# Reordering the opening and the first turn of a gated block with soft experts, with two small loads moved between queues

## The edit

The table `cst`, first part (`small`), is loaded third on SyncE's queue, after x and W, instead of second on ScalarE's; the slots come fourth instead of second, and batch 0's context is second on ScalarE's queue. The slots' sum of squares comes from VectorE's batch statistics (variance and mean) instead of a ScalarE square and a VectorE reduction. The other hunks move work in the engines' lists: the context squares, the scales on GpSimd, the rounding of the slots, the first logits of batches 0 and 1, the counts and the one-hot tables.

```diff
--- before.py
+++ after.py
@@ -112,6 +112,8 @@
         slot_raw = sb("slot_raw", [P, ET, D])
         slot_n = sb("slot_n", [P, ET, D])
         slotT = sb("slotT", [P, ES])
+        slot_stats = sb("slot_stats", [P, ET // 2, 6])
+        slot_sq = sb("slot_sq", [P, ET])
         slot_ss = sb("slot_ss", [P, ET])
         slot_ms = sb("slot_ms", [P, ET])
         slot_r = sb("slot_r", [P, ET])
@@ -155,7 +157,6 @@
 
         iota = CT[0:PL, B - 1, 0, :]
         ctx_sb = CT[0:PL + 1, B - 1, 1:3, :].rearrange("p j n -> p (j n)").rearrange("p (b d) -> p b d", b=B)
-        s_sq = CT[:, B - 1, 3, :]
         ctx_sq = CT[0:PL, B - 2, 0:2, :].rearrange("p j n -> p (j n)").rearrange("p (b d) -> p b d", b=B)
 
         h = C[:].rearrange("p t q -> p (t q)").rearrange("p (u j q) -> p u j q", u=2, j=HT)
@@ -208,7 +209,8 @@
         s_Wc = sem("s_Wc")
         s_ngs = sem("s_ngs")
         s_slotss = sem("s_slotss")
-        s_ssq = sem("s_ssq")
+        s_slotst = sem("s_slotst")
+        s_slotsq = sem("s_slotsq")
         s_slotms = sem("s_slotms")
         s_slotr = sem("s_slotr")
         s_grid = sem("s_grid")
@@ -225,6 +227,7 @@
         s_sn = sem("s_sn")
         s_snhi = sem("s_snhi")
         s_snlo = sem("s_snlo")
+        s_ctxss0 = sem("s_ctxss0")
         s_ctxss = sem("s_ctxss")
         s_ctxms = sem("s_ctxms")
         s_ctxone = sem("s_ctxone")
@@ -306,8 +309,9 @@
         @block.sync
         def _(sp):
             sp.dma_start(x_sb[:, 0, :], x[0].rearrange("(p t) d -> p (t d)", t=NT)).then_inc(ld_x[0], 16)
+            sp.dma_start(W_sb[:], WT_in).then_inc(ld["W"], 16)
+            sp.dma_start(cst[:, 0:C_FIRST], small[:, 0:C_FIRST]).then_inc(ld["small"], 16)
             sp.dma_start(slot_raw[:], slot_embeds.rearrange("e s d -> (e s) d").rearrange("(j p) d -> p j d", p=P)).then_inc(ld["slots"], 16)
-            sp.dma_start(W_sb[:], WT_in).then_inc(ld["W"], 16)
             sp.dma_start(cst[:, C_FIRST:], small[:, C_FIRST:]).then_inc(ld["rest"], 16)
             sp.dma_start(ctx_sb[:, 1:, :], ctx_in[1:B].rearrange("b p d -> p b d")).then_inc(ld["ctx"], 16)
             for b in range(1, B):
@@ -390,7 +394,10 @@
                                         ALU.subtract).then_inc(w_lo_ready, 1)
 
             def ctx_scale(b0, b1_):
-                pool.wait_ge(s_ctxss, b1_)
+                if b0:
+                    pool.wait_ge(s_ctxss, b1_ - b0)
+                else:
+                    pool.wait_ge(s_ctxss0, 1)
                 nc.gpsimd.tensor_scalar(ctx_ms[:, b0:b1_], ctx_ss[:, b0:b1_], 1.0 / DG, RMS_EPS, ALU.mult, ALU.add).then_inc(s_ctxms, 1)
                 pool.wait_ge(s_ctxms, 1 if b1_ == 1 else 2)
                 pool.wait_ge(s_ctxone, 1)
@@ -405,9 +412,9 @@
 
             pool.wait_ge(ld["small"], 16)
             nc.gpsimd.tensor_tensor(gg_col[:], cols[:, V_NG:V_NG + 1], cols[:, V_SG:V_SG + 1], ALU.mult).then_inc(s_ggcol, 1)
+            scale1(0, 1)
             ctx_scale(0, 1)
             gains(0, 1)
-            scale1(0, 1)
             pool.wait_ge(s_slotms, 1)
             pow_half(slot_r[:], slot_ms[:], P, ET).then_inc(s_slotr, 1)
             pool.wait_ge(ld["slots"], 16)
@@ -423,10 +430,12 @@
             for b in range(B):
                 if b + 1 < B:
                     scale2(b + 1)
-                if b + 2 < B:
-                    scale1(b + 2, b + 3)
+                if b == 1:
+                    scale1(3, 4)
                 if b + 1 < B:
                     normalised(b + 1)
+                if b == 0:
+                    scale1(2, 3)
                 if b < B - 1:
                     shift(b, 0 if b < B - 2 else HALF)
                     if b + 2 < B:
@@ -442,12 +451,11 @@
         @block.scalar
         def _(act):
             act.dma_start(lens_i[:], lens).then_inc(ld["lens"], 16)
-            act.dma_start(cst[:, 0:C_FIRST], small[:, 0:C_FIRST]).then_inc(ld["small"], 16)
             act.dma_start(ctx_sb[:, 0, :], ctx_in[0]).then_inc(ld["ctx0"], 16)
 
             def square_ctx(b):
                 act.wait_ge(ld["ctx0"], 16)
-                nc.scalar.activation(ctx_sq[:, b, :], ctx_sb[0:PL, b, :], ACT.Square, accum_out=ctx_ss[:, b:b + 1]).then_inc(s_ctxss, 1)
+                nc.scalar.activation(ctx_sq[:, b, :], ctx_sb[0:PL, b, :], ACT.Square, accum_out=ctx_ss[:, b:b + 1]).then_inc(s_ctxss0, 1)
 
             def scaled_product(b):
 
@@ -509,13 +517,11 @@
 
             act.wait_ge(s_half, 1)
             nc.scalar.activation(gelu_try[:], half_neg[:, 0:1], ACT.Square).then_inc(s_table, 1)
-            square_ctx(0)
-            act.wait_ge(ld["slots"], 16)
-            nc.scalar.activation(s_sq, slot_raw[:].rearrange("p j d -> p (j d)"), ACT.Square).then_inc(s_ssq, 1)
             act.wait_ge(s_x0T, 1)
             nc.scalar.activation(xT[:, 0, :, :], pT[0][:].rearrange("p (t q) -> p t q", q=P), ACT.Copy).then_inc(s_xT0, 1)
             act.wait_ge(ld["small"], 16)
             nc.scalar.activation(tanh_g[:], cst[:, C_GATES:C_GATES + 2], ACT.Tanh).then_inc(s_tanh, 1)
+            square_ctx(0)
             act.wait_ge(s_Wcp, 1)
             act.wait_ge(s_tanh, 1)
             nc.scalar.activation(Wc[:], pL[0][:, 0:D], ACT.Copy, scale=tanh_g[:, 0:1]).then_inc(s_Wc, 1)
@@ -528,10 +534,10 @@
             act.wait_ge(s_ggcol, 1)
             nc.scalar.activation(slotT[:], pT[1][:], ACT.Copy, scale=gg_col[:, 0:1]).then_inc(s_slotTs, 1)
             round_x1T(0)
+            act.wait_ge(s_sn, 1)
+            nc.scalar.activation(sn_hi[:], pT[1][:], ACT.Copy, scale=-ROOT_D).then_inc(s_snhi, 1)
             for b in range(1, B):
                 patches(b)
-            act.wait_ge(s_sn, 1)
-            nc.scalar.activation(sn_hi[:], pT[1][:], ACT.Copy, scale=-ROOT_D).then_inc(s_snhi, 1)
             scaled_product(1)
             act.wait_ge(s_depp, 2)
             nc.scalar.activation(depool[:, 1:, :], pM[0:PL + 1, 0:(B - 1) * D].rearrange("p (b d) -> p b d", d=D), ACT.Copy,
@@ -719,9 +725,6 @@
             dve.wait_ge(s_bound, 1)
             nc.vector.tensor_scalar(inside[:], bound[:], 0.0, None, ALU.is_ge).then_inc(s_inside, 1)
             token_stats1(0)
-            dve.wait_ge(ld["W"], 16)
-            dve.wait_ge(ld["small"], 16)
-            nc.vector.tensor_scalar(Wg[:], W_sb[:], cols[:, V_GRES:V_GRES + 1], GAIN1, ALU.mult, ALU.mult).then_inc(s_Wg, 1)
             def repeated(b0, b1_):
 
                 dve.wait_ge(s_rows, 1)
@@ -736,34 +739,51 @@
                 dve.wait_ge(s_counts, 2 if b0 else 1)
 
             repeated(0, 1)
+            dve.wait_ge(ld["W"], 16)
+            dve.wait_ge(ld["small"], 16)
+            nc.vector.tensor_scalar(Wg[:], W_sb[:], cols[:, V_GRES:V_GRES + 1], GAIN1, ALU.mult, ALU.mult).then_inc(s_Wg, 1)
             dve.wait_ge(s_iota, 1)
             mark_begun(0)
-            dve.wait_ge(s_ssq, 1)
-            nc.vector.tensor_reduce(slot_ss[:], s_sq.rearrange("p (j d) -> p j d", j=ET), AX.X, ALU.add).then_inc(s_slotss, 1)
+
+            dve.wait_ge(ld["slots"], 16)
+            for k in range(ET // 2):
+                last = nc.vector.bn_stats(slot_stats[:, k, :], slot_raw[:, 2 * k:2 * k + 2, :].rearrange("p i d -> p d i"))
+            last.then_inc(s_slotst, 1)
+            dve.wait_ge(s_slotst, 1)
+            slot_mean = slot_stats[:].rearrange("p k (i s) -> p (k i) s", i=2)[:, :, 1]
+            slot_var = slot_stats[:].rearrange("p k (i s) -> p (k i) s", i=2)[:, :, 2]
+            nc.vector.tensor_tensor(slot_sq[:], slot_mean, slot_mean, ALU.mult).then_inc(s_slotsq, 1)
+            dve.wait_ge(s_slotsq, 1)
+            nc.vector.scalar_tensor_tensor(slot_ss[:], slot_var, 1.0 / D, slot_sq[:], ALU.mult, ALU.add).then_inc(s_slotss, 1)
             dve.wait_ge(s_slotss, 1)
-            nc.vector.tensor_scalar(slot_ms[:], slot_ss[:], NORM_FLOOR ** 2, 1.0 / D, ALU.max, ALU.mult).then_inc(s_slotms, 1)
+            nc.vector.tensor_scalar(slot_ms[:], slot_ss[:], NORM_FLOOR ** 2 / D, None, ALU.max).then_inc(s_slotms, 1)
             make_onehot(0)
             repeated(1, B)
             dve.wait_ge(ld["ctx"], 16)
-            for b in range(1, B):
+
+            def square_ctx(b):
                 nc.vector.scalar_tensor_tensor(ctx_sq[:, b, :], ctx_sb[0:PL, b, :], 1.0, ctx_sb[0:PL, b, :], ALU.mult, ALU.mult,
                                                accum_out=ctx_ss[:, b:b + 1]).then_inc(s_ctxss, 1)
+
+            square_ctx(1)
+            square_ctx(2)
             residual1(0)
             token_stats2(0)
-            mark_begun(1)
+            square_ctx(3)
             rest_x1T(0)
             token_stats1(1)
             dve.wait_ge(s_snhi, 1)
             nc.vector.scalar_tensor_tensor(sn_lo[:], pT[1][:], -ROOT_D, sn_hi[:].bitcast(F32), ALU.mult, ALU.subtract).then_inc(s_snlo, 1)
-            make_onehot(1)
-            mark_begun(2)
+            mark_begun(1)
 
             for b in range(B):
                 scaled_logits(b, 0)
+                if b < 2:
+                    make_onehot(b + 1)
```

(48 more changed lines are left out.)

## The program it belongs to

```python
def rmsnorm(x, g, eps=RMS_EPS):
    return x * rsqrt(mean(square(x)) + eps) * g
def xattn(embeds, patch_embeds, patch_lens, W_in, b_in, g_res, g_init):
    h = einsum('bld,ed->ble', rmsnorm(embeds, g_res), W_in) + b_in
    h_patch = rmsnorm(patch_embeds, g_init)[..., :128]
    bidx = cumsum(patch_lens, axis=1) - 1
    # boundary_mask is 1 at bidx; s is a linear scan of h_patch over the 77 patches
    plug = clip(cumsum(boundary_mask, axis=1) - 1, 0, 76)
    return s[arange(B)[:, None], plug] + h
def ffn(x, ...):
    xn, sn = l2norm_scaled(x) * norm_gamma, l2norm_scaled(slot_embeds) * slot_norm_gamma
    logits = einsum('bnd,esd->bnes', xn, sn)
    dispatch = softmax(logits, axis=1)                     # over tokens
    combine = softmax(logits.reshape(b, n, e * s), axis=-1)  # over slots
    slots = einsum('bnd,bnes->besd', xn, dispatch)
    h = gelu(einsum('besd,edh->besh', slots, w1) + b1)
    eo = einsum('besh,ehd->besd', h, w2) + b2
    return einsum('bmd,bnm->bnd', eo, combine)
x = x + tanh(g_xattn[0]) * xattn(layernorm(x), ctx, lens, ...)
x = x + tanh(g_ffn[0]) * ffn(layernorm(x), ...)
```

## Where the time went without the edit

| what | value |
|---|---|
| time, median of 2 runs | 111.86 us |
| the profiled execution, its own time | 111.91 us |
| the profiled execution, span in the trace | 110.1 us |
| granted TensorE clock, mean | 1.0 |
| TensorE products busy | 101.2 us (92% of the span) |
| VectorE busy | 71.7 us (65%) |
| ScalarE busy | 59.0 us (54%) |
| GpSimd busy | 54.7 us (50%) |

### Its profile

One profiled execution on the slowest core, in us unless ns is written; L12 is line 12 of the kernel. 1 busy time (PEld: TensorE's weight loads), 2 busy tenths in 40 slices (PEclk: granted clock), 3 DMA queues, 4 the chain that ended last, 5 costly groups with the idle time before them and its releaser, 6 DMA issues.

```text
span 110.1 us, 2153 instructions
## 1 busy us (share of the span) xinstructions
PE 101.2 (92%) x766; PEld 90.5 (82%) x766; DVE 71.7 (65%) x182; ACT 59.0 (54%) x141; POOL 54.7 (50%) x71
## 2 busy tenths in 40 slices
PE   5999578958999899998999999999999999999990
PEld 2579336747879899787899899999999999999990
DVE  4579998996799759787797977484333233207151
ACT  1475367395867975968994793954445550000000
POOL 5189774979998949991899800013344000000000
DMA  2999999990000000000000000000000000000431
GB/s 77 259 305 401 347 341 331 332 271 7 0 3 0 0 9 0 0 0 0 0 6 0 0 0 0 0 6 0 0 0 9 0 0 0 0 6 25 166 128 62
DMA packets 8644, 8.51 MB, mean 77 GB/s; under 512 B 770, under 2 KB 6202, under 8 KB 8634
## 3 DMA queue, kind: packets, MB, share of 16 engines
q1 hardware_dynamic: 8311, 8.28, 23.8%
q10 hardware_dynamic: 323, 0.10, 0.4%
HBM read 7.33 MB, written 1.05 MB: 76 GB/s over the span
## 4 chain that ended last, share of the span: by engine, by line
PE 71%; DVE 18%; POOL 3%; issue 3%; ACT 2%; DVEq 0%
PE pM L1128 7%; PE pL L1150 6%; PE pU L1128 6%; PE pL L903 6%; PE pM L950 6%; PE pL L1116 5%; DVE negL L634 4%; PE pR L1150 3%; PE pT L855 3%; DVE cmin L645 3%; PE pV L1116 3%; PE pT L915 2%; POOL negL L379 2%; DVE CT L749 2%; PE pR L1116 2%
## 5 line engine op out<-in xcount | busy, mean ns | idle before, releaser
L389 POOL TENSOR_TENSOR w_lo<-w_sb,w_hi 128x512 fp32r<-128x512 f32 x8 | 10.2, 1274 | 16.8 <-DVE w_hi L811 12.9
L379 POOL TENSOR_TENSOR negL<-rows,negL 128x512 f32<-128x512 f32 x10 | 12.7, 1291 | 4.3 <-ACT rows L504 4.3
L634 DVE TENSOR_SCALAR_CACHE_REDUCE negL<-pL,c 128x512 f32<-128x512 f32 x16 | 11.7, 747 | 3.3 <-PE pL L903 3.2
L476 ACT ACTIVATE C<-negL,nmC 128x512 f32<-128x512 f32 x16 | 11.4, 714 | 2.5 <-DVE negL L634 2.5
L950 PEld LDWEIGHTS pM<-zs,negL 128*128 128x128 f32 x72 | 9.3, 191 | 2.1 <-ACT negL L488 1.7
L488 ACT ACTIVATE negL<-negL 128x512 f32<-128x512 f32 x15 | 9.4, 635 | 2.9 <-POOL negL L379 2.7
L950 PE MATMUL pM<-zs,negL 128*128 128x129 f32 x72 | 10.5, 282 | 0.3
L586 ACT ACTIVATE C<-pL,cst 128x256 f32<-128x256 f32 x16 | 6.8, 480 | 4.9 <-PE pL L1116 4.9
L915 PE MATMUL pT<-ident,C 128*128 128x128 f32 x64 | 9.1, 273 | 0.0
L498 ACT ACTIVATE CT<-pT 128x512 f32<-128x512 f32 x14 | 8.0, 605 | 2.0 <-PE pT L915 2.0
L345 POOL TENSOR_TENSOR c<-var,half_neg 128x4 f32<-128x4 f32 x8 | 8.3, 1039 | 0.7
(11 more groups left out here) (211 smaller groups left out, 264.5 us busy)
## 6 DMA issues: line engine op xcount, KB each, us to landing
w_sb<-in_L_ffn_w SPq DMA_DIRECT2D x16, 256.0 KB, 6.3
x_sb<-in_x SPq DMA_DIRECT2D x4, 256.0 KB, 5.4
xT<-in_xT SPq DMA_DIRECT2D x3, 256.0 KB, 5.8
out_y<-x_sb SPq DMA_DIRECT2D x3, 256.0 KB, 2.0
b_sb<-in_L_ffn_b SPq DMA_DIRECT2D x1, 512.0 KB, 6.8
slot_raw<-in_L_ffn_slot_embeds SPq DMA_DIRECT2D x1, 256.0 KB, 3.5
out_y<-x_sb SPq DMA_DIRECT2D x2, 128.0 KB, 1.7
CT<-in_ctx SPq DMA_DIRECT2D x1, 234.0 KB
```

The source lines that it names most:

```text
L379: nc.gpsimd.tensor_tensor(negL[:, b % 2, t, :], rows[:], negL[:, b % 2, t, :], ALU.subtract).then_inc(shifted, 1)
L389: nc.gpsimd.tensor_tensor(w1_lo[:, e % W_RING, :], w1_sb[:, e, :], w1_hi[:, e % W_RING, :].bitcast(F32), ALU.subtract).then_inc(w_lo_ready, 1)
L476: nc.scalar.activation(C[:, t, :], negL[:, b % 2, t, :], ACT.Exp, bias=nmC[:, b, t:t + 1], scale=-1.0, accum_out=sumC[:, b, t:t + 1]).then ...
L634: nc.vector.tensor_scalar(negL[:, b % 2, t, :], pL[t % 2][:], c2[:, b, t:t + 1], None, ALU.mult, ALU.min, accum_out=nmC[:, b, t:t + 1]).th ...
```

## Expected

The prediction saw no full engine where the change acts, but a web of waits over four engines in the first 28 us. Gains of 1.0 + 0.3 = 1.3 us from 111.86 gave about 110.5 us, range 109.2 to 111.8.

## Timing with the edit

Change in run time: +0.59%.

The changed kernel takes 112.48 us (median of 43 executions), against 111.87 us for the kernel before (median of 42). The ratio is 1.0059, with a 95% interval of 1.0042 to 1.0077: it is slower by about 0.6%. The forecast was 110.5 us, between 109.2 and 111.8. Every ratio in this document is against the kernel before, measured beside the kernel in question.

The account below looks back on a forecast made before the run.

Parts of the forecast that it names:

- GpSimd's first shift: On GpSimd, the 1.29 us shift of batch 1's normalisation would start at 26.4 instead of 27.41 us; 1.0 us of the gain.
- the hoisted logits: Batch 1's logits, 1.41 us on the chain before, would move to idle TensorE time, adding perhaps 0.3 us of gain.
- batch 1's scale: On GpSimd, this scale was placed at 16.8 us against an end at 16.89 before, holding batch 1's products, addition and normalisation.
- The residual: In VectorE's opening, the first residual would start near 11.2 us instead of 12.10, with one context square fewer before it.
- the first scaled logits: In VectorE's opening, they would start near 16 us instead of 17.83, some 1.8 us earlier; not all was expected to last.
- the last context square: Now behind the first residual and its statistics, this square would still hold GpSimd's scale of batch 1, placed at 16.8 us.
- The rival named beforehand: Slower case at 112.6 us: late first products and a one-hot delaying the first turn; chance of slower 0.06.
- a late small table: Part of the slower case: the small table, third in its queue, would help hold the first products.
- a late patch: First patch and depooling slip some 1.5 us behind ScalarE's tanh; in the slower case the patch helps hold the first products.
- a one-hot between two scaled logits: Part of the slower case: a 0.75 us one-hot between two scaled logits would delay the first turn.

## Afterwards

### Why the prediction was wrong

**The measured outcome and its main cause.** The kernel became slower by 0.6% because the new order of the end of turn 0 costs more than the earlier opening brings, and because TensorE's clock falls in about half of the executions. Turn 0 is the first of the four turns of the kernel, one for each batch; at its end TensorE transposes the combine weights of batch 0, and the first slot product follows, which needs the exponential of the first shift. Of the 0.61 us between the medians, 0.33 are there at a full clock (112.20 against 111.87 us), and the falls add 0.28. From the second residual to the first slot product it is 9.36 us before and 10.54 us after. The new turn makes 0.82 us of the 1.18 (10.19 with the clock held up and 10.17 with the old opening, against 9.36), the clock about 0.35. The residual itself came 0.70 us earlier, so 1.18 - 0.70 = 0.48 us is lost, and the span grew by 0.5. Part of the earlier residual is the new turn's own (0.44 us, see below), so its net price is 0.82 - 0.44 = 0.38 us. The times confirm it: the new turn with the old opening took 112.27 us (ratio 1.0033, 1.0002 to 1.0064), 0.38 us above the 111.89 measured beside it, and the new opening with the old turn and the TensorE wait filled took 111.40 us (ratio 0.9972, 0.9948 to 0.9995). The changed kernel with the same wait filled, which differs from it in the turn alone, took 112.20 us (1.0025, 0.9999 to 1.0051), so with this opening the turn costs 0.6 us by the ratios (0.0053 of 111.9) and 0.8 us by the medians.

**Where the sum failed.** The prediction added two gains: 1.0 us, by which GpSimd's first shift, by the slots' minima of batch 0, would start earlier (26.4 instead of 27.41), and 0.3 us for the hoisted logits. That puts the first slot product near 28.6; it came at 30.39. Up to the end of the minima's product, the TensorE product whose copy the shift reads, 0.23 us was gained where the sum has 1.0, and behind it 0.71 us was lost instead of 0.3 gained: 0.77 + 1.01 = 1.78 us.

**The first failed step: the hoisted logits.** The prediction let batch 1's first logits leave the chain for idle TensorE time, for a gain of 0.3 us. There was none in their new place. In the kernel before, the transposes, six logits products and the one-hot's product take 0.87 + 1.41 + 0.89 = 3.17 of the 3.21 us between the minima's product and the first slot product: TensorE is full there, and an order can't shorten it. The new order keeps both pieces of logits inside this stretch (26.47 and 28.04). TensorE's idle time lies before it, where the rounded rest that the products read was not ready (it ended at 26.36). The stretch became longer by 0.71 us. The count for batch 2, a product on TensorE, came into it (0.22 us). The first logits run directly behind the rounding rest that they need and show 0.91 us instead of 0.70. And the last transposes now end behind the logits; ScalarE copies them before it may compute the exponential of the first shift, and TensorE, ready at 30.08, waits 0.31 us for that. The sum is 0.22 + 0.21 + 0.31 = 0.74, near the 0.71; the other 0.11 us of the turn's 0.82 lie before the minima's product. The mistake was to look for the price of the hoist where the logits were taken away, and not at what now stands behind them in the lists of two engines.

**The second: the way to the shift, and the shift as the thing that decides.** The forecast followed GpSimd to the first shift at 26.4 us and carried its gain to the end. But it placed batch 1's scale, from which it counted, only 0.09 us earlier than before, and named nothing that shortens the way from there to the shift: from the end of the scale to the start of the shift it is 10.52 us before, 9.6 by the forecast, 10.25 measured. It had GpSimd's operations and not the path over the other engines. From the scale (16.93) it goes through ScalarE's addition and depooling copy and the one-hot's product to the second residual (19.85), then over the minima (bound by VectorE with the clock held up, by TensorE's slowed products in the profiled execution) to the end of the minima's product (26.47) and ScalarE's copy of it, for which GpSimd waited 0.27 us. The shift started at 27.18 (26.99 with the clock held up), and even that gain of 0.23 to 0.42 us was worth nothing: in the kernel before, TensorE was ready at 29.87 and the exponential ended at 29.86. Two paths end there together, and the forecast had priced one. In turn 1 the chain goes on from the slot product, through batch 1's third logits and VectorE, and the 0.48 us stays in it to the end.

**The third: the clock was not thought of.** The earlier first logits leave TensorE idle from 17.17 to 18.66 us, since the scale of batch 1 did not come earlier. From 20.00 to 24.00 the granted clock is then 0.57 on average, with 0.50, the 1.2 GHz level, from 20.5 to 23, and products of 0.40 us take 0.60 to 0.63. A mean clock under 0.99 is found in 20 of the 43 executions compared; their median is 112.65 us, that of the others 112.20. Five small products in the gap removed the fall in all 12 executions (and in all six where the logits were put back as well, against a fall in three of six without the products) and brought 112.20 us, ratio 1.0025 instead of 1.0059; the two intervals overlap, so the size is less certain than the direction. By the Trainium skill, "TensorE: Matmul & The Clock Gate", section "What's actually happening", the array's clock is halved after idleness, and the moment varies from run to run; this trace agrees with the two levels, 0.50 and 1.00, and the executions differ by more than the moment, since the fall comes in 20 of 43 and not in the others. A fall is not peculiar to this gap either: the kernel before had one in 2 of the 46 executions with a clock on record beside the experiments (113.47 and 113.75 us), where its trace shows a gap of 0.29 us.

**What was right.** The residual was placed near 11.2 us and started at 11.03; the first scaled logits near 16, and they started at 15.67. It was also right that most of this would not last, and that GpSimd's scale of batch 1 holds it: placed at 16.8, it ended at 16.93. But that it holds through the last context square is half the truth. With batch 3's context square put back before the first residual, the context's power started 0.8 us earlier, and the scale still ended at 16.79, now behind the statistics of batch 1. And the scale reaches further than was said: through ScalarE's depooling copy and the one-hot's product it holds TensorE's third logits (19.57 against 19.69), which ended 2.04 of the 2.16 us at once. Of the 0.70 us by which the second residual did come earlier, 0.44 belong to the turn and not to the opening: with the old opening it started at 20.11, because batch 2's statistics no longer stand before it.

**The rival named beforehand.** The slower case was put at 112.6 us, near the 112.48 measured, but for other reasons: a late small table and a late patch, and a one-hot between two scaled logits. The table was not late (its first user on GpSimd ran at 4.18 us, before at 4.82), and neither was the first residual. The late patch was real but small: GpSimd's product for it came 1.13 us later (7.87 against 6.74), the depooling copy 0.54 (9.42 against 8.88), where the prediction put 1.5 for both. The one-hot did harm only where the logits were put back to the head of turn 1: there TensorE waited 0.81 us for it, and the kernel took 112.95 us.

**What stays open.** With batch 3's square put back before the first residual the kernel took 112.12 us (1.0003, 0.9975 to 1.0030) at an unchanged turn. That interval does not touch the changed kernel's (1.0042 to 1.0077), and no clock fell in its 11 executions; whether it is really better than the filled wait (1.0025) the intervals do not tell, nor do they part it from the kernel with the old turn (0.9972); its first slot product starts at the same 30.15 as with the filled wait. That the new turn as a whole costs time is shown; the three parts of the 0.71 us were read from the trace and not taken away one by one, so the hoist's own share is argued. The opening's gain is shown by the times alone, since the trace taken of it is of its slowest execution. And the loads and the new slot statistics were not tried alone.

### What to carry to other kernels

Before work is moved forward in an engine's list, add up what the engine already does in the new place: where it is full, the move can only reorder, and whoever waits for the instructions that are pushed back pays. An earlier start is worth what it is worth at the next point where paths meet; follow every path into that point, since two that end within 0.01 us of each other cannot be shortened by way of one. Work that is pulled ahead of a wait leaves a gap at the wait, and on TensorE a gap can cost clock as well; a few small products in it are a cheap insurance.

### What the runs showed of the hardware

- After a TensorE gap of 1.49 us (in an opening where it was partly idle before, too) the granted clock fell to 0.50 some 2 us later, for about 3 us, in the profiled execution; the mean clock shows a fall in 20 of 43 executions of one and the same program. With the logits put back the profiled execution has a gap of 1.48 us and a clock of 1.00, and three of six executions had the fall. With gaps of 0.29 us (the profile of before), 0.41 us (the wait filled) and 0.67 us (the square first) the profiled executions show 1.00.
- A context square on VectorE, of one and the same form, takes 0.40 us with GpSimd idle (at 12.43) and 1.29 us beside GpSimd's multiplication of two tiles (at 9.48). The Trainium skill, "GPSIMD Engine Reference", section "1. Specifications", says that GpSimd shares its interfaces to SBUF with VectorE and that instructions with two SBUF inputs contend; these two rows agree.
